# A query projection computed from seven part products in a float32 attention, state-space and feed-forward kernel

## The edit

Each query product of 256 output features by 512 tokens is taken as a 2 by 2 by 2 block product: output features in two parts of 128, tokens in two parts of 256 (early and late), input features in two parts of 512 (lo and hi). It is formed from seven part products instead of eight. Each is four matmuls of 128 x 128 by 256 tokens. VectorE forms four sums of weight parts for each of the four feature blocks (each 128 x 512), and four sums of parts of x for each token group (each 128 x 1,024); it then forms the four quarters of the output by seven additions of 128 x 256 that read PSUM, while ScalarE copies only the first product. Four banks of PSUM go round instead of three. The softmax has a third buffer, and the scores of tile 1 have banks of their own. The matmul that spreads the means of group 0 stands behind two value products, and that of group 1 behind the first part product of block 1. The order of VectorE's work is written out anew, the powers stand behind the queries, and the weights of the output projection come by one transfer behind the last part product. WqT is laid out on the host with the two halves of the output features paired.

```diff
 
+        QUAD, TOK = KD // 2, 2 * P
+        sum_at = [[R_BC + i * BANK for i in range(3)],
+                  [R_O + 4 * D + i * BANK for i in range(3)],
+                  [R_O + 4 * D + (3 + i) * BANK for i in range(3)],
+                  [R_O + 7 * D, R_O + 7 * D + BANK, R_BC + 3 * BANK]]
+        wq_sum = [[shaped(take(BANK, at), k=QUAD, n=P) for at in row] for row in sum_at]
+        lo, hi = slice(0, QUAD), slice(QUAD, KD)
+        early, late = slice(0, TOK), slice(TOK, BANK)
+        x_sum = [[shaped(take(D, R_U + (4 + i) * D), k=QUAD, t=TOK) for i in range(3)],
+                 [xcT[0][:, lo, early], xcT[0][:, lo, late], xcT[0][:, hi, early]]]
...
+        q_first, q_u2, q_u3 = take(TOK, R_H - TOK), take(TOK, R_H), take(TOK, R_SKIP + BANK)
+        soft.append(shaped(take(HEADS * SQ, R_SKIP), h=HEADS, k=SQ))
...
-        K0, V0, Q0, Q1, K1, V1, PROJ = 0, KD, 2 * KD, 3 * KD, 4 * KD, 5 * KD, 6 * KD
+        K0, V0, K1, V1, PROJ = 0, KD, 2 * KD, 3 * KD, 4 * KD
+        NP = KD // 2
+        P1, P6, P7, P5, P2, P4, P3 = range(1, 8)
+        U2, U3, C22, U4, C11, C21, C12 = range(1, 8)
+        Q_END = 7 * 2 * NP
+
+        def q_bank(p, product):
+            return bank((1, 2, 3, 0)[(7 * p + product - P1) % 4], TOK)
+
+        def score_bank(t, e):
+            return bank((4 if t == 1 else 6) + e, TOK)
...
-            sp.wait_ge(mean_full, 2)
-            sp.dma_start(dskip, Dskip[None, :].broadcast_to([P, D])).then_inc(dskip_loaded, 16)
-            sp.wait_ge(proj_full, Q1)
-            sp.dma_start(woT[:, 0:KD // 2], woT_d[:, 0:KD // 2]).then_inc(wo_in, 16)
-            sp.wait_ge(proj_full, K1)
-            sp.dma_start(woT[:, KD // 2:KD], woT_d[:, KD // 2:KD]).then_inc(wo_in, 16)
+            sp.wait_ge(q_full, Q_END)
+            sp.dma_start(woT, woT_d).then_inc(wo_in, 16)
+            sp.dma_start(bT, bT_d).then_inc(b_in, 16)
...
+            pool.wait_ge(q_full, 7 * NP)
+            nc.gpsimd.memset(probsT, 0.0).then_inc(probs_zero, 1)
...
-            def queries(p):
-                if p == Q1:
-                    act.wait_ge(s_full, TG)
-                projected(p, qT[:, p % KD, :])
+            def first_product(p):
+                act.wait_ge(q_full, 7 * p + P1)
+                if p:
+                    act.wait_ge(q_read, 7 * (p - 1) + C11)
+                copy(q_first, q_bank(p, P1)).then_inc(first_copied, 1)
...
+            def centre(g, ks):
 
                 dve.wait_ge(mean_full, g + 1)
                 dve.wait_ge(xT_in[g], 16)
-                for k in range(KD):
-                    tt(xcT[g][:, k, :], xcT[g][:, k, :], bank(3), ALU.subtract).then_inc(xc_ready, 1)
+                for k in ks:
+                    tt(xcT[g][:, k, :], xcT[g][:, k, :], bank((3, 6)[g]), ALU.subtract).then_inc(xc_ready, 1)
+
+            def wq_s12(p):
+
+                w, (s1, s2, s4) = wqT[:, p], wq_sum[p]
+                dve.wait_ge(wq_in[p], 16)
+                tt(s1, w[:, lo, P:2 * P], w[:, hi, P:2 * P], ALU.add).then_inc(wq_sums, 1)
+                dve.wait_ge(wq_sums, 4 * p + 1)
+                tt(s2, s1, w[:, lo, 0:P], ALU.subtract).then_inc(wq_sums, 1)
+
+            def wq_s34(p):
+                w, (s1, s2, s4) = wqT[:, p], wq_sum[p]
+                tt(w[:, lo, P:2 * P], w[:, lo, 0:P], w[:, lo, P:2 * P], ALU.subtract).then_inc(wq_sums, 1)
+                dve.wait_ge(wq_sums, 4 * p + 2)
+                tt(s4, w[:, hi, 0:P], s2, ALU.subtract).then_inc(wq_sums, 1)
+
+            def x_t1(g):
+                dve.wait_ge(xc_ready, KD * (g + 1))
+                if g:
+                    dve.wait_ge(q_full, 7 * (NP - 1) + P1)
+                tt(x_sum[g][0], xcT[g][:, lo, late], xcT[g][:, lo, early], ALU.subtract).then_inc(x_sums, 1)
+
+            def x_t2(g):
+                dve.wait_ge(x_sums, 4 * g + 1)
+                if g:
+                    dve.wait_ge(q_full, 7 * (NP - 1) + P7)
+                tt(x_sum[g][1], xcT[g][:, hi, late], x_sum[g][0], ALU.subtract).then_inc(x_sums, 1)
+
+            def x_t3(g):
+                tt(xcT[g][:, lo, late], xcT[g][:, hi, late], xcT[g][:, lo, late], ALU.subtract).then_inc(x_sums, 1)
+
+            def x_t4(g):
+                dve.wait_ge(x_sums, 4 * g + 2)
+                if g:
+                    dve.wait_ge(q_full, 7 * (NP - 1) + P2)
+                tt(x_sum[g][2], xcT[g][:, hi, early], x_sum[g][1], ALU.subtract).then_inc(x_sums, 1)
+
+            def u2(p):
+                dve.wait_ge(first_copied, p + 1)
+                dve.wait_ge(q_full, 7 * p + P6)
+                if p:
+                    dve.wait_ge(q_read, 7 * p)
+                tt(q_u2, q_first, q_bank(p, P6), ALU.add).then_inc(q_read, 1)
+
+            def u3(p):
+                dve.wait_ge(q_full, 7 * p + P7)
+                dve.wait_ge(q_read, 7 * p + U2)
+                tt(q_u3, q_u2, q_bank(p, P7), ALU.add).then_inc(q_read, 1)
+
+            def quarter22(p):
+                if p == NP:
+                    dve.wait_ge(s_full, TG)
+                dve.wait_ge(q_full, 7 * p + P5)
+                dve.wait_ge(q_read, 7 * p + U3)
+                tt(qT[:, NP + p % NP, late], q_u3, q_bank(p, P5), ALU.add).then_inc(q_read, 1)
+
+            def u4(p):
+                tt(q_u2, q_u2, q_bank(p, P5), ALU.add).then_inc(q_read, 1)
+
+            def quarter11(p):
+                dve.wait_ge(q_full, 7 * p + P2)
+                tt(qT[:, p % NP, early], q_first, q_bank(p, P2), ALU.add).then_inc(q_read, 1)
+
+            def quarter21(p):
+                dve.wait_ge(q_full, 7 * p + P4)
+                tt(qT[:, NP + p % NP, early], q_u3, q_bank(p, P4), ALU.add).then_inc(q_read, 1)
+
+            def quarter12(p):
+                dve.wait_ge(q_full, 7 * p + P3)
+                dve.wait_ge(q_read, 7 * p + U4)
+                tt(qT[:, p % NP, late], q_u2, q_bank(p, P3), ALU.add).then_inc(q_read, 1)
...
-                sc = soft[t % 2]
-                if t >= 2:
-                    dve.wait_ge(pT_ready, t - 1)
+                sc = soft[t % 3]
+                if t >= 3:
+                    dve.wait_ge(pT_ready, t - 2)
                 mask = causal[:, None, :].broadcast_to([P, HEADS // 2, SQ])
                 for e in range(2):
-                    ins = tt(sc[:, e::2, :], shaped(bank(6 + e, BANK // 2), h=HEADS // 2, k=SQ), mask, ALU.add)
+                    ins = tt(sc[:, e::2, :], shaped(score_bank(t, e), h=HEADS // 2, k=SQ), mask, ALU.add)
                     chain.one(ins) if e == 0 else ins.then_inc(s_read, 1)
...
-            tile_stats(0)
-            centre(0)
-            tile_stats(1)
+            for t in range(TG):
+                tile_stats(t)
+            mean_diagonals(0)
+            centre(0, range(KD))
+            dve.wait_ge(const_ready, 2)
+            wq_s12(0)
+            x_t1(0)
+            x_t2(0)
+            wq_s34(0)
+            x_t3(0)
+            x_t4(0)
+            tile_stats(4)
+            tile_stats(5)
+            u2(0)
+            tile_stats(6)
+            u3(0)
+            tile_stats(7)
+            mean_diagonals(1)
+            quarter22(0)
+            u4(0)
+            wq_s12(1)
+            wq_s34(1)
+            quarter11(0)
+            quarter21(0)
+            quarter12(0)
+
+            centre(1, range(4))
+            u2(1)
+            u3(1)
+            centre(1, range(4, KD))
+            quarter22(1)
+            u4(1)
+            wq_s12(2)
+            wq_s34(2)
+            quarter11(1)
+            quarter21(1)
+            quarter12(1)
+
             angles()
-            centre(1)
+            u2(2)
+            u3(2)
+            quarter22(2)
+            u4(2)
+            wq_s12(3)
+            wq_s34(3)
+            quarter11(2)
+            quarter21(2)
+            quarter12(2)
...
+            u2(4)
+            shifted(0)
+            u3(4)
+            shifted(1)
+            shifted(2)
+            weights(0)
+            quarter22(4)
+            u4(4)
+            quarter11(4)
+            turned_weights(0)
+            quarter21(4)
+            quarter12(4)
+
+            weights(1)
+            u2(5)
+            turned_weights(1)
+            u3(5)
+            shifted(3)
+            quarter22(5)
+            u4(5)
+            quarter11(5)
+            quarter21(5)
+            weights(2)
+            quarter12(5)
+
+            turned_weights(2)
+            u2(6)
+            u3(6)
+            weights(3)
+            quarter22(6)
+            u4(6)
...
+            def quarter_product(to, w, xs):
+                for k in range(QUAD):
+                    last = nc.tensor.matmul(to, w[:, k, :], xs[:, k, :], start=k == 0, stop=k == QUAD - 1)
+                last.then_inc(q_full, 1)
+
+            def q1(p):
+
+                c, g = p % NP, p // NP
+                if g == 0:
+                    pe.wait_ge(wq_in[c], 16)
+                if c == 0:
+                    pe.wait_ge(xc_ready, KD * g + QUAD)
```

(205 more changed lines are left out.)

20 lines of the change are left out of this document (1 added, 19 removed).

## What the kernel has to compute

```python
def reference(x, ctx_512, L0_xattn_Wq, L0_xattn_Wkv_expand, L0_xattn_Wout, ...):
    def _L0_xattn_ref(q, latent_kv, Wq, Wkv_expand, Wout):     # 16 heads of 64
        qp = q @ Wq.T                                          # (1024, 1024) @ (1024, 1024), float32
        k, v = split(latent_kv @ Wkv_expand.T, 2)              # 256 inputs each
        scores = einsum(qh, kh) / sqrt(64)                     # causal, 32 tokens in a sequence
        return (softmax(scores) @ vh) @ Wout.T
    x = x + _L0_xattn_ref(_layernorm(x), ctx_512, Wq, Wkv_expand, Wout)
    x = x + _L0_attn_ref(_layernorm(x), ...)     # a linear state-space layer
    x = x + _L0_ffn_ref(_layernorm(x), ...)      # four feed-forward steps, a gate, a norm
    return x
```

## The kernel as it stood

| | us |
|---|---|
| Median of three runs | 695.78 |
| The three runs | 692.25, 697.88, 695.78 |
| The profiled execution's own time | 697.62 |
| Its span | 695.8 |
| TensorE matmul busy in the span | 666.5 |
| VectorE busy in the span | 281.6 |
| ScalarE busy in the span | 101.7 |
| GpSimd busy in the span | 77.9 |
| TensorE from the first query product to the last (start 35.26, end 158.72) | 123.46 |

### Profiler output for the unedited kernel

The page is one execution under the profiler, slowest core; times in us unless marked ns, Lnnn a source line. Parts: engine busy times, 40 slices in busy tenths (PEclk is TensorE's granted clock), DMA queues, the critical chain, the costliest instruction groups (busy, mean ns, idle before and its releaser), DMA issues. The chain is left out here.

```text
span 695.8 us, 12398 instructions
## 1 busy us (share of the span) xinstructions
PE 666.5 (96%) x5504; PEld 306.6 (44%) x5504; DVE 281.6 (40%) x586; ACT 101.7 (15%) x165; POOL 77.9 (11%) x93
## 2 busy tenths in 40 slices
PE   9999998999898999999998998999989998999996
PEld 4444445444555555545555432443342343243442
DVE  2633216600697655567557620111111102010797
ACT  2312102213320000000001121101001201010222
POOL 3000200000003212331133000000000000040222
PEclk9999999999999999999999998999999999999999
DMA  8970030008074102131038999999999998999953
GB/s 329 422 269 30 0 122 3 2 0 347 20 272 183 60 29 93 61 121 60 8 122 322 349 364 378 360 367 355 376 353 341 367 338 329 398 360 378 409 231 130
DMA packets 27557, 157.53 MB, mean 226 GB/s; under 512 B 3600, under 2 KB 4592, under 8 KB 13936
## 3 DMA queue, kind: packets, MB, share of 16 engines
q1 hardware_dynamic: 24336, 147.73, 55.5%
q10 hardware_dynamic: 3168, 9.01, 3.5%
HBM read 144.67 MB, written 12.06 MB: 225 GB/s over the span
## 5 line engine op out<-in xcount | busy, mean ns | idle before, releaser
L1163 PE MATMUL ps<-mem 128*128 128x512 f32 x448 | 197.0, 594 | 0.0
L1358 PE MATMUL ps<-mem 128*32 128x512 f32 x1024 | 132.2, 598 | 1.7 <-ACT mem L554 1.7
L1163 PEld LDWEIGHTS ps<-mem 128*128 128x128 f32 x448 | 83.0, 190 | 97.6 <-issue 94.1
L1197 PE MATMUL ps<-mem 128*128 128x512 f32 x256 | 111.8, 595 | 0.0
L554 ACT ACTIVATE mem<-ps 128x512 f32<-128x512 f32 (+1 forms) x91 | 51.7, 583 | 380.7 <-PE ps L1149 249.8
L1197 PEld LDWEIGHTS ps<-mem 128*128 128x128 f32 x256 | 48.1, 190 | 58.7 <-issue 58.4
L1461 PE MATMUL ps<-mem 128*32 128x512 f32 x512 | 66.4, 609 | 5.0 <-DMA mem<-in_L_ffn_d_w_dram 5.0
L1029 DVE TENSOR_TENSOR mem<-ps,mem 128x512 f32<-128x512 f32 x16 | 11.1, 691 | 147.4 <-PE ps L1358 147.3
L1473 PE MATMUL ps<-mem 128*32 128x256 f32 x1024 | 65.7, 380 | 4.7 <-DMA mem<-in_L_ffn_d_w_dram 4.7
L482 POOL TENSOR_TENSOR mem<-mem 128x1 f32<-128x1 f32 (+3 forms) x26 | 18.8, 727 | 393.6 <-DVE mem L1002 199.2
L1358 PEld LDWEIGHTS ps<-mem 128*32 128x32 f32 x1024 | 33.0, 111 | 51.0 <-issue 38.8
(11 more groups left out here) (146 smaller groups left out, 446.4 us busy)
## 6 DMA issues: line engine op xcount, KB each, us to landing
mem<-in_L_ffn_d_w_dram SPq DMA_DIRECT2D x86, 1024.0 KB, 7.5
mem<-in_x_dram SPq DMA_DIRECT2D x2, 2048.0 KB, 19.4
mem<-in_xT_dram SPq DMA_DIRECT2D x2, 2048.0 KB, 25.7
mem<-in_WqT_dram SPq DMA_DIRECT2D x4, 1024.0 KB, 24.7
mem<-in_WoT_dram SPq DMA_DIRECT2D x2, 2048.0 KB, 7.5
mem<-in_L_ffn_gate_w_dram SPq DMA_DIRECT2D x1, 4096.0 KB, 18.0
mem<-in_x_dram SPq DMA_DIRECT2D x8, 512.0 KB, 3.5
mem<-in_L_ffn_agg_w_dram SPq DMA_DIRECT2D x4, 1024.0 KB, 6.8
```

The source lines that it names most:

```text
L1163: last = nc.tensor.matmul(dst, l, r, start=(k == 0), stop=(k == len(lhsTs) - 1))
L1197: last = nc.tensor.matmul(bank(p % 3), wqT[:, c // 2, k, (c % 2) * P:(c % 2 + 1) * P], xcT[g][:, k, :], start=(k == 0), stop=(k == KD - 1))
L1358: last = nc.tensor.matmul(bank(4 + n)[r, :], zT[:, k, r], gw[:, k, n * BANK:(n + 1) * BANK], start=(k == 0), stop=(k == KD - 1))
```

## On the chip

The kernel now needs 0.65% less time.

The kernel got faster, by a third of what was forecast: the median of 20 runs is 690.83 us (684.65 to 697.59), that of the kernel before 695.09 us (691.57 to 697.88), and the ratio is 0.9935 with a 95% interval of 0.9913 to 0.9957. That is 4.3 us, where 13 were expected. (The ratio leaves out two disturbed runs of the changed kernel, the two highest.)

What follows compares the result with a forecast made beforehand. TensorE was taken to bound the query stretch, its matmuls running back to back. Products -12.8, score waits -2 and new waits on VectorE +2 made about -13 us: 683 us, in 678 to 692.

Steps and rivals of the forecast that it cites:

- Products: Query stretch: 256 records of 512 columns, 110.5 us, become 448 of 256 columns at 0.218 us, 97.7 us: 12.8 us less.
- VectorE: Query stretch: part additions, weight sums and sums of x give VectorE some 46 us more work, against 98 us of products.
- The 2 us of new waits of TensorE on VectorE: First two query blocks: VectorE also has four tiles' statistics, so TensorE newly waits on it, 2 us.
- The waits at the scores: Scores in the query stretch: about 2 us of TensorE waits mostly go, with the second bank pair and third buffer.
- The later stages only start earlier.: Stages behind the queries: their transfers follow TensorE's progress, so they should give nothing back.
- The strongest case for a slower kernel: Query products: load not hidden, 0.265 us a record, products 118.7 us, kernel near 706 us; slower by over 1%: 0.07.

## Review

### Why the prediction missed the size

The main cause, outright: the seven part products do save what was forecast, 13.3 us of TensorE's time, and with an earlier start it comes to over 14. About half of it is lost again while TensorE does the scores and weighted sums: it runs out of instructions there, stands idle for 8.23 us instead of 4.23, and does the matmuls behind two of the gaps at half clock. Two things show that it is the instructions. The instructions come in packets of 256, which are 128 matmul records with their weight loads. In the two kernels and four variants of them with the scores as they are, all 22 gaps without a releaser in the first 235 us lie 65 to 88 records above a multiple of 128, counted from TensorE's first, in the changed kernel at 81, 80, 67 and 66; with 128 instructions more at the very start they lie at 81, 80, 67, 66 and 65, though now at other matmuls. And with the scores in a quarter of the instructions, in both kernels (one matmul with 128 weight columns in place of four with 32, which leaves out the right keys for three sequences of four), these gaps were gone and nothing was lost: the part ahead of the feed-forward steps became 14.6 us shorter by the change, instead of 6.8, and the medians were 683.55 and 698.83 us.

Point by point:

- Products: forecast 12.8 us less, from 448 records at 0.218 us. Right: 0.217 us, 13.3 us less. With one part product done twice the kernel took 703.12 us, 12.3 more, so each is paid in full. One row was misread on the way. The matmuls of 128 columns, whose spacing of 0.190 us was taken for the weight load alone, ran partly at half clock (granted 0.50 from 224 to 226 us); the same 24 records take 2.94 us later on, 0.123 us each. The weight load had more room to hide than was thought.
- VectorE: forecast some 46 us more work, hidden. Right: additions at 0.42, weight sums at 0.71 and sums of x at 1.22 us make 44.5 us, and TensorE waited for none of them. The 2 us of new waits of TensorE on VectorE, forecast for the first two blocks, were an overestimate; there are none.
- The waits at the scores: forecast to go, 2 us, with a third softmax buffer and a second pair of banks. This step failed. The 2 us were waits of 0.94 and 0.99 us in the scores of tile 3, and the second had no releaser in the profile, as had one of 1.31 us in the stage behind; a buffer can't end those. The wait for VectorE, 0.94 us, went, but the two scores that now stand next to each other got a gap of 2.30 us in their midst, and those of tile 3 one of 1.24 us. TensorE's waits at scores and weighted sums rose by 4.0 us in all.
- "The later stages only start earlier." This failed too. The keys of group 1 start 11.0 us earlier, the first transposes behind the attention only 6.8. A gap of 2.84 us opened in front of a weighted sum whose code was not changed. The diff moved it in the instruction stream. That such a place matters was shown by 32 tiny matmuls at the very start, which alter no wait: this gap became one of 1.45 us one record ahead of the sum's end, and the kernel before, in which no gap had stood in a weighted sum, got two there, 1.27 and 2.28 us. It became 14 us slower (ratio 1.0202), 8.1 us of it ahead of the feed-forward part; the changed one became 3.5 to 5.2 us faster, of which 0.6 us lie ahead of that part.
- The clock had no term at all. Two stretches at half clock cost 5.00 - 3.72 and 5.28 - 3.70 us, 2.9 us.
- The start had none either. The first query product starts 1.2 us earlier, as TensorE no longer waits 0.99 us for VectorE ahead of the matmul that spreads the means of group 0.

The account of the two profiles up to the state-space part is then: start -1.2, products -13.3, gaps +4.0, clock +2.9, together -7.6 us, against 6.8 seen. The profiled executions differ by 7.9 us and the medians by 4.3, as the one of before lies 2.5 us over its median and the one of after 1.1 us under; where single executions differ was not found, so some 2.5 us of what the medians lack stay without a place. The feed-forward part, from its first gate matmuls to the end of the span, which the change does not touch, took between 310.4 and 317.9 us in the profiles of the two kernels and six variants of them, so it can hide several us of any single pair.

The strongest case for a slower kernel, weight loads that don't hide under 256 columns, did not come about: a record took 0.217 us, where 0.265 was feared.

What TensorE's instruction buffer holds, and how early it asks for more, stays open. So does what fills the time before it goes on: around the gap of 2.30 us the DMA view has a packet near 87.9 us and the next near 91.7 us, and TensorE went on at 90.62 us. The Trainium skill, in "Runtime: NRT & Kernel Launch", section "Instruction fetch mechanics", says that instructions come in blocks of 16 KiB, 256 instructions, by a queue of the sequencer's own, and that the cost of crossing a block is mostly hidden. The traces agree on the block (16.4 KB a packet). On the cost they differ: gaps of up to 2.84 us came with it here, in runs where 256 instructions are done in 1.29 us, and the measurement decides.

### What to carry to other kernels

Count instructions as well as columns: where a run of very short matmuls takes as many instructions in 1.3 us as one packet brings, idle time of TensorE with no releaser is a limit of its own, and neither more buffers nor another order of the short runs removed it here (8.03 us of gaps for 8.23 in the order tried); fewer and wider matmuls did. In such a kernel an edit that adds or removes TensorE instructions can move these gaps. Here 128 instructions more came with 15 us on the time of one kernel and 3.5 to 5.2 us off that of the other, not all of it by the gaps. So a change's own worth is found by pairing it with the same kernel in which the short runs are thinned, or, less surely, by shifting both. And a wait should be counted as a gain only if the profile names the releaser that the change takes away.

### What was not expected of the hardware

- 128 instructions more at the start, 2.65 us of work in the kernel before, moved its median from 693.92 (the runs beside it) to 708.76 us.
- The granted clock fell to 0.50 behind gaps of 2.30 and 2.84 us; behind gaps of 1.24 us (scores of tile 3) and 1.31 us (kernel before, 176 us) it stayed at 1.0. The length of the gap alone doesn't decide: with the tiny matmuls it fell behind one of 1.58 us (eight matmuls in 5.40 us instead of 3.70), and with the scores spread out it stayed behind one of 1.55 us (24 in 5.45 us, as elsewhere). It also fell with no gap at all, behind 3.76 us of matmuls of 32 moving columns and 128 weight columns that followed one another without a break in the profile: the 16 records behind them took 5.41 us instead of 3.72. The Trainium skill, in "TensorE: Matmul & The Clock Gate", part 1 on the clock gate, has the two levels as idle and busy states at 1.2 and 2.4 GHz; the traces agree on the levels, and show the lower one granted after 3.76 us in which the profile has a matmul under way all the time.
- Float32 matmuls with 128 x 128 weights hid their loads entirely under 256 columns: 0.217 us a record, half of the 0.431 us at 512 columns.
